# Graph attention and mixture-of-experts kernel: two residual products of the second graph layer moved into its attention, value weights split there, another tile order in the norms

**Profile.** One profiled execution on the slowest core, in us unless ns is written; L12 is line 12 of the kernel. 1 busy time (PEld: TensorE's weight loads), 2 busy tenths in 40 slices (PEclk: granted clock), 3 DMA queues, 4 the chain that ended last, 5 costly groups with the idle time before them and its releaser, 6 DMA issues.

```text
span 1156.7 us, 19050 instructions
## 1 busy us (share of the span) xinstructions
PE 1051.2 (91%) x6176; PEld 658.3 (57%) x6177; DVE 743.6 (64%) x1327; ACT 559.0 (48%) x741; POOL 193.5 (17%) x182
## 2 busy tenths in 40 slices
PE   5998768999969699999989669999999999999997
PEld 3555457745746476556677525555555555555554
DVE  6677768793545554528988588971116988989511
ACT  2677556500331124428873446861116877878411
POOL 2000000092005513108000120201001210204000
PEclk9999979999979899997999679999999999999999
DMA  8300010021500830011012659991004999999300
GB/s 300 98 0 1 31 78 1 1 92 53 127 0 2 174 56 1 1 39 68 2 42 96 216 207 375 353 359 33 6 18 157 395 358 390 364 375 375 118 16 3
DMA packets 92144, 155.60 MB, mean 135 GB/s; under 512 B 36388, under 2 KB 36468, under 8 KB 92095
## 3 DMA queue, kind: packets, MB, share of 16 engines
q1 hardware_dynamic: 89694, 149.20, 37.2%
q0 software_dynamic: 2400, 5.77, 1.4%
HBM read 153.21 MB, written 7.77 MB: 139 GB/s over the span
## 4 chain that ended last, share of the span: by engine, by line
PE 76%; DVE 12%; issue 4%; DMA 3%; ACT 3%; DVEq 1%; POOL 1%; SPq 0%; ACTq 0%; POOLq 0%
PE psum L1397 32%; PE psum L1617 17%; PE psum L1592 16%; PE psum L1386 2%; PE psum L1434 2%; PE psum L1601 2%; DMA low<-in_x_dram 1%; DMA low<-in_L_ffn_W_dram 1%; DVE area L1267 1%; PE psum L1513 1%; PE psum L1588 1%; DVE low L1078 1%; DVE low L1079 1%; PE psum L1449 1%; ACT low L866 1%
## 5 line engine op out<-in xcount | busy, mean ns | idle before, releaser
L1267 DVE TENSOR_TENSOR area<-low,area 128x1536 f16<-128x1536 f32 x144 | 245.7, 1753 | 12.4 <-ACT area L911 11.9
L1397 PE MATMUL psum<-area,low 128*125 128x512 f16 (+4 forms) x1116 | 245.6, 381 | 4.6 <-DVE low L1254 2.6
L1592 PE MATMUL psum<-area,low 128*128 128x512 f16 x972 | 220.5, 381 | 0.0
L1617 PE MATMUL psum<-area,low 128*128 128x384 f16 x1296 | 219.2, 327 | 0.0
L911 ACT ACTIVATE area<-low 128x1536 f16<-128x1536 f32 x138 | 200.4, 1484 | 33.6 <-DMA low<-in_L_ffn_W_dram 27.1
L1397 PE MATMUL psum<-area 125*128 125x64 f16 (+10 forms) x1452 | 199.0, 291 | 8.2 <-DVE area L1238 3.7
L1397 PEld LDWEIGHTS psum<-area,low 128*125 128x125 f16 (+2 forms) x1116 | 143.4, 141 | 101.6 <-issue 60.7
L1617 PEld LDWEIGHTS psum<-area,low 128*128 128x128 f16 x1296 | 127.3, 98 | 80.6 <-issue 1.7
L1397 PEld LDWEIGHTS psum<-area 125*128 125x128 f16 (+3 forms) x1452 | 129.0, 124 | 61.8 <-issue 12.7
L1592 PEld LDWEIGHTS psum<-area,low 128*128 128x128 f16 x972 | 95.5, 98 | 113.7 <-issue 2.7
L922 ACT ACTIVATE low<-psum 128x512 f32<-128x512 f32 x54 | 31.9, 591 | 160.8 <-PE psum L1592 157.7
(11 more groups left out here) (223 smaller groups left out, 1204.9 us busy)
## 6 DMA issues: line engine op xcount, KB each, us to landing
low<-in_L_ffn_W_dram SPq DMA_DIRECT2D x144, 768.0 KB, 8.0
area<-in_L_gnn_W_dram SPq DMA_DIRECT2D x2, 3072.0 KB, 12.0
area<-in_L_gnn_Wr_dram SPq DMA_DIRECT2D x2, 3072.0 KB, 16.3
area<-in_L_ffn_Wv_dram SPq DMA_DIRECT2D x6, 384.0 KB, 6.4
area<-in_L_ffn_Wq_dram SPq DMA_DIRECT2D x6, 384.0 KB, 6.3
area<-in_L_ffn_Wk_dram SPq DMA_DIRECT2D x6, 384.0 KB, 6.8
area<-in_L_ffn_Wp_dram SPq DMA_DIRECT2D x2, 1152.0 KB, 7.2
low<-in_x_dram SPq DMA_DIRECT2D x5, 375.0 KB
```

The costliest lines, as they stand in the source:

```text
L1267: dve.tensor_tensor(low_, raw_view(u), high_, ALU.subtract).then_inc(low_ok, 1)
L1397: ins = pe.matmul(place(name)[0:parts, at:at + w], left(q), right(q)[:, at:at + w], start=(q == 0), stop=(q == k - 1))
L1592: ins = pe.matmul(psum[:, (c % 2) * BANK:(c % 2 + 1) * BANK], ht[x_][:, k, :], w1_s[c][w_][:, k, :], start=False, stop=(k == KD - 1 and x_ ...
L1617: ins = pe.matmul(psum[:, (4 + q) * BANK:(4 + q) * BANK + D // 2], hidT[c % 2][x_][:, j, :], w2_s[c][w_][:, j, q * D // 2:(q + 1) * D // 2 ...
```

**Timings so far.**

| | before |
|---|---|
| median of 3 runs | 1158.85 us (1154.31 to 1162.18) |
| the profiled execution's own time | 1158.79 us |
| its span in the trace | 1156.7 us |
| TensorE matmuls busy | 1051.2 us, 91% |
| VectorE busy | 743.6 us, 64% |
| ScalarE busy | 559.0 us, 48% |
| GpSimd busy | 193.5 us, 17% |
| mean granted TensorE clock | 0.957 |

**Reference program.**

```python
x = x + gnn(_layernorm(x), edge_index, ...)
x = x + ffn(_layernorm(x)[None], ...)[0]

def gnn(x, ...):                                  # 625 nodes, 768 wide
    h = gat_conv(x, edges, W1, ..., heads=4)      # 4 x 256
    h1 = relu(layer_norm(h, g1, be1)) + (x @ Wr1 + br1)
    h = gat_conv(h1, edges, W2, ..., heads=1)     # 1 x 768: the second graph layer
    return layer_norm(h, g2, be2) + (h1 @ Wr2 + br2)   # h1 @ Wr2: the residual product

def gat_conv(x, edges, W, a_src, a_dst, b, heads):
    xl = x @ W
    e = leaky_relu(alpha_src[src] + alpha_dst[dst], 0.2)
    alpha = softmax of e over the edges of each dst
    return segment_sum(xl[src] * alpha, dst) + b

def ffn(x, ...):
    h = _ln(x)                                    # q, k, v = h @ Wq, h @ Wk, h @ Wv
    x = x + causal_attention(q, k, v) @ Wp + bp
    h2 = _ln(x)
    return x + moe_top1(h2)                       # 8 experts, 768 -> 3072 -> 768
```

**Patch.** The plan puts `res2` 0 and 1 right after the source row of layer 2. TensorE computes the first 512 columns of `res2` 0 ahead of the source row, the rest of it and `res2` 1 behind it; ScalarE empties both to `res2_early`, in SBUF, at step 2 of the attention. The split of the value weights moves: its high part on ScalarE to just ahead of the attention, its low part on VectorE to step 3. SyncE loads `x` when all scores have passed through the mask, in parts of 112 and 13 rows, and then `Wq`. `NORM_ORDER` and VectorE's order after the attention are changed.

```diff
-NORM_ORDER = (("res2", 0), ("res2", 1), ("hT", 0), ("res2", 2), ("V", 0), ("hT", 1), ("res2", 3), ("hT", 2),
-              ("res2", 4), ("V", 1), ("hT", 3), ("V", 2), ("hT", 4), ("V", 3), ("V", 4))
+EARLY_RES2 = 2
+NORM_ORDER = (("res2", 2), ("hT", 0), ("res2", 3), ("hT", 1), ("V", 0), ("hT", 2), ("res2", 4), ("hT", 3), ("V", 1),
+              ("V", 2), ("hT", 4), ("V", 3), ("V", 4))
...
                 plan.append((("src_row", layer, 0), "A"))
+                if layer == 2:
+                    plan += [(("res2", t), "A") for t in range(EARLY_RES2)]
...
+        res2_early = [A(0, KD * D + t * D, D, P) for t in range(EARLY_RES2)]
...
             load_heads(staged[:, 0:KD * D], Wv, wv_in)
-            done(sp, ("agg", 2, T - 1))
-            for t in range(T):
-                sp.dma_start(total[:, t, :], x[t * P:(t + 1) * P, :]).then_inc(x2_in, 16)
+            sp.wait_ge(neg_ok, (HEADS + 1) * T)
+            for t in range(T):
+                for r0, r1 in ((0, 112), (112, P)):
+                    sp.dma_start(total[r0:r1, t, :], x[t * P + r0:t * P + r1, :]).then_inc(x2_in, 16)
...
                     xl2_copy(T - 1)
+                    weights_high(wv_in, staged[:, 0:KD * D], wv_parts)
...
+                    if layer == 2 and i == 2:
+                        for t in range(EARLY_RES2):
+                            done(act, ("res2", t))
+                            emptied_by(("res2", t), act.activation(res2_early[t], place(("res2", t), D, P), ACT.Copy,
+                                                                   scale=1.0 / SCALE_UP))
...
-            done(act, ("agg", 2, T - 1))
-            weights_high(wv_in, staged[:, 0:KD * D], wv_parts)
...
+                    if layer == 2 and i == 3:
+                        weights_low(1, staged[:, 0:KD * D], wv_parts)
...
-            weights_low(1, staged[:, 0:KD * D], wv_parts)
-
-
-            dve.wait_ge(x2_in, 16 * T)
+
+
+            dve.wait_ge(x2_in, 32 * T)
 
             def residual_norm(t):
-                done(dve, ("res2", t))
-                emptied_by(("res2", t), dve.scalar_tensor_tensor(
-                    out=total[:, t, :], in0=place(("res2", t), D, P), scalar=1.0 / SCALE_UP, in1=total[:, t, :],
-                    op0=ALU.mult, op1=ALU.add))
+                if t < EARLY_RES2:
+                    was_emptied(dve, ("res2", t))
+                    link(dve.tensor_tensor(total[:, t, :], res2_early[t], total[:, t, :], ALU.add))
+                else:
+                    done(dve, ("res2", t))
+                    emptied_by(("res2", t), dve.scalar_tensor_tensor(
+                        out=total[:, t, :], in0=place(("res2", t), D, P), scalar=1.0 / SCALE_UP, in1=total[:, t, :],
+                        op0=ALU.mult, op1=ALU.add))
+                    was_emptied(dve, ("res2", t))
                 dve.wait_ge(epi_b, T + t + 1)
-                was_emptied(dve, ("res2", t))
...
-            for t in (0, 1):
-                residual_norm(t)
+            residual_norm(0)
+            residual_norm(1)
             hT_lows(0)
             residual_norm(2)
-            V_low(0)
             hT_lows(1)
             residual_norm(3)
+            V_low(0)
             hT_lows(2)
             residual_norm(4)
+            hT_lows(3)
+            weights_low(2, staged[:, 0:KD * D], wq_parts)
             V_low(1)
-            weights_low(2, staged[:, 0:KD * D], wq_parts)
-            hT_lows(3)
...
+                    if i == 0 and behind:
+                        behind()
...
-            graph_attention(2, 1, D, xl2)
             pe.wait_ge(g_low, 2)
+            by_h1("res2", 0, wr2_parts, 0, BANK, False)
+
+            def early_residuals():
+                by_h1("res2", 0, wr2_parts, BANK)
+                for t in range(1, EARLY_RES2):
+                    by_h1("res2", t, wr2_parts)
+
+            graph_attention(2, 1, D, xl2, early_residuals)
```

More of the change, by code:

```diff
@@ L170, in gnn_moe_kernel @@
         wv_parts, wk_parts, wp_parts = (parts(s, KD * D) for s in (0, 1, 1))
+        res2_early = [A(0, KD * D + t * D, D, P) for t in range(EARLY_RES2)]
+        assert KD * D + EARLY_RES2 * D <= SW
         wq_parts = [T_[:, q * KD * D // 2:(q + 1) * KD * D // 2].bitcast(F16) for q in range(2)]
@@ L761, in graph_high, with weights_high @@
                 act.activation(high_low[0], staged, ACT.Copy, scale=SCALE_UP).then_inc(g_high, 1)
+            def weights_high(loaded, whole, high_low):
+                act.wait_ge(loaded, 16 * KD)
+                act.activation(high_low[0], whole, ACT.Copy, scale=SCALE_UP).then_inc(w_high, 1)
             for layer, heads in ((1, HEADS), (2, 1)):
@@ L808, in V_high @@
                 act.activation(Vt[0][:, t, :], place(("V", t), D, P), ACT.Copy, scale=1.0 / SCALE_UP).then_inc(part_high, 1)
-            def weights_high(loaded, whole, high_low):
-                act.wait_ge(loaded, 16 * KD)
-                act.activation(high_low[0], whole, ACT.Copy, scale=SCALE_UP).then_inc(w_high, 1)
-            done(act, ("agg", 2, T - 1))
-            weights_high(wv_in, staged[:, 0:KD * D], wv_parts)
             act.wait_ge(small_in, 80)
@@ L1066, in source_diagonals, with weights_low @@
                 ins.then_inc(row_ok, 1)
+            def weights_low(n, whole, high_low):
+                dve.wait_ge(w_high, n)
+                dve.scalar_tensor_tensor(out=high_low[1], in0=whole, scalar=SCALE_UP, in1=high_low[0], op0=ALU.mult,
+                                         op1=ALU.subtract).then_inc(w_low, 1)
             def graph_attention(layer, heads, width, agg, bias_row, behind=None):
@@ L1149, in _ @@
             normal2(T - 1)
[L1151 to L1154, removed]
             def hT_lows(t):
@@ L1388, in turn, with product @@
                 ins.then_inc(made, 1)
-            def product(name, k, left, right, width, parts):
-                free(pe, name)
-                at = 0
+            def product(name, k, left, right, width, parts, first=0, whole=True):
+                if first == 0:
+                    free(pe, name)
+                at = first
                 while at < width:
@@ L1399, in product @@
                     at += w
-                ins.then_inc(made, 1)
+                if whole:
+                    ins.then_inc(made, 1)
             pe.wait_ge(bounds_v, 1)
@@ L1438, in _, with graph_attention @@
                 pe.matmul(high, zero16[:, 0:P], zero16[:, 0:N - BANK], start=False, stop=True).then_inc(made, 1)
-            def graph_attention(layer, heads, width, xl):
+            def graph_attention(layer, heads, width, xl, behind=None):
                 n_, before_ = heads * T, 0 if layer == 1 else HEADS * T
@@ L1465, in _, with by_h1 @@
             pe.wait_ge(g_low, 1)
-            def by_h1(name, t, high_low):
+            def by_h1(name, t, high_low, first=0, width=D, whole=True):
                 product((name, t), 3 * KH, lambda k: h1T[PARTS[k % 3][0]][:, k // 3, t * P:(t + 1) * P],
-                        lambda k: v3(high_low[PARTS[k % 3][1]], KH)[:, k // 3, :], D, P)
+                        lambda k: v3(high_low[PARTS[k % 3][1]], KH)[:, k // 3, :], width, P, first, whole)
             for t in range(T + 1):
```

**Effect.** New time over old: 0.9837, so faster.

| | before | after |
|---|---|---|
| median | 1158.34 us (4 runs, 1154.31 to 1162.18) | 1140.99 us (4 runs, 1140.20 to 1141.50) |
| ratio to before | | 0.9837, 95% interval 0.9816 to 0.9857 |
| the profiled execution's span | 1156.7 us | 1138.1 us |
| TensorE matmuls busy | 1051.2 us, 91% | 1045.4 us, 92% |
| VectorE busy | 743.6 us | 743.4 us |

A forecast was written before the change was run, and what follows sets the result against it. TensorE was taken to bound the kernel apart from two holes; 8.2 us up to hT 0 plus 7.8 us behind it gave 16.0, less about 1 for small waits: 1144 us, range 1139 to 1151.

The forecast's parts named there:

- The first hole: TensorE's idle time around layer 2's source row, before the first aggregation: filled with residual products, first aggregation 2.7 us later than before.
- The load of x: Before hT 0, behind the last aggregation: the 17 us load begins some 20 us earlier and is hidden.
- something that fits into slack: The value weights' split during the attention: fits slack of ScalarE and VectorE; last aggregation ends near 377 instead of 374.2.
- The next limit: GpSimd's four 1.8 us passes after the last aggregation: hT 0 14.6 us behind it, TensorE idle 6.8 us instead of 9.9.
- one product fewer behind hT 0: TensorE's work after hT 0: one residual product fewer remains there, gaining another 7.8 us.
- The margin of 1 us for small waits: Taken off the 16.0 us sum: about 1 us for small waits, with no new hole above 1 us expected.
- The strongest way to the other side: Weight split and copies stall the attention, norms of over 7 us per tile become the limit; gain lost, time 1161.
- some us: Norms after the attention: the new order leaves each some us of slack, so no new hole above 1 us.

**Why the forecast held, point by point.**

The forecast was 1144 us, from 1139 to 1151; the kernel took 1141.0. The main cause of the gain is idle time of TensorE that went in the stage between the end of the second layer's xl2 products and the last value products: its waits there fell from 21.6 to 8.6 us, and the stage from 123.3 to 107.2 us, 16.1 of the 17.4 us between the medians. The remaining 3.2 us of the stage are matmuls that ran at a higher granted clock, 0.95 on average instead of 0.90. What lies outside the stage is not explained by the edits.

**The first hole is filled for a small delay.** The forecast said that the first aggregation would begin 2.7 us later while 15.6 us of products were done. It began 2.4 us later, counted from the end of xl2. That the two agree so well is in part luck: products and source row took 16.9 us instead of the 18.2 counted, because the source row's 12 matmuls took 1.3 us in the chain, at the full clock, and not 2.6; and what follows them took 1.5 us and not 0.5, because ScalarE copied the second product to SBUF ahead of the transposed probabilities. The value weights' split and the two copies to SBUF held the attention up very little: TensorE waited 0.4 us for ScalarE's transposed probabilities, and from the first aggregation to the evacuation of the last it took 34.3 us instead of 35.0.

**The load of x was the first thing that held the norms, and it is hidden.** Put back behind the last aggregation, in parts of 125 rows as before, it cost 9.0 us at hT 0 (the transposes of the first normed tile) and 10 us in the time, 1152.6 us against 1142.5 for the changed kernel on another chip. The forecast put this down to the start alone, 20 us earlier (it was 19.3). The change also loads x in parts of 112 and 13 rows instead of 125, and with them the DMA engines moved 265 GB/s instead of 126. Start and parts were only put back together, so it is not shown that the earlier start is what hides the load; by an estimate from the rates, either alone would hide most of it. The early load, however, does not work alone: with the value weights' split back in its old place hT 0 came 6.2 us later and the kernel took 1151.2 us. The forecast named the load and passed over the split as something that fits into slack. Before, it lay beneath the wait for x; without that wait it stands ahead of the first norm on VectorE.

**The next limit is GpSimd; here the size was off.** The forecast gave hT 0 14.6 us after the last aggregation and TensorE 6.8 us of idle time; it was 16.0 and 8.2. (Its terms, 3.8 us to the passes, 7.2 of passes and 3.4 of roots and norm, add up to 14.4.) The term that was too small is the four scaling passes, counted at 1.8 us each as they run alone: they took 8.8 us and not 7.2. Rows of both engines show why, from the timeline of the changed kernel:

```profile
381.29 2.08 DVE L984 TENSOR_SCALAR area<-area,smalls 125x768 f32<-125x768 f32 x1 [1.07 <-POOL smalls L579]
383.03 2.00 POOL L604 TENSOR_TENSOR area<-area 125x768 f32<-125x768 f32 x1
383.29 2.56 DVE L1181 TENSOR_TENSOR low<-area,low 125x768 f32<-125x768 f32 x1
384.99 2.51 POOL L603 TENSOR_TENSOR area<-area 125x768 f32<-125x768 f32 x1
385.88 2.44 DVE L1189 TENSOR_TENSOR low<-area,low 125x768 f32<-125x768 f32 x1
387.58 2.40 POOL L604 TENSOR_TENSOR area<-area 125x768 f32<-125x768 f32 x1
```

With the wait for x gone, VectorE's additions for the first norm run at the same time as GpSimd's passes, and both get slower: 2.4 to 2.6 us instead of 0.96, and 2.0 to 2.5 instead of 1.8. With GpSimd's passes over tiles 3 and 4 cut to two columns VectorE's passes were back at 0.68, 0.95 and 0.96 us, hT 0 came 4.7 us sooner and the kernel took 1138.6 us against 1142.5. So the passes, through both engines, make 4.7 us of the remaining 8.2; with them cut, 3.5 us of idle time are left, for the chain of additions, statistics and roots itself. GpSimd as the limit is only half the story: VectorE's slowed additions and the statistics behind them ended 0.4 us before GpSimd's last pass. The Trainium skill, page SBUF — State Buffer, section Who interferes with whom, says that "a DVE instruction with two SBUF inputs contends with a GpSimd instruction that reads SBUF". By that rule the additions and the weights' split suffer (the split took 4.95 us alone and 6.55 beside GpSimd's pass), and the evacuations from PSUM (1.02 us) do not; the traces agree in all three, and also in the statistics, which read one SBUF operand and take 1.02 us either way. The normalisation is slowed too, 2.08 us beside GpSimd's pass and 0.68 without it, though a single SBUF tensor is its input, so in these traces two inputs in SBUF are not the only case.

**The order is part of the gain.** The forecast counted 7.8 us for "one product fewer behind hT 0" without saying that this needs a product in front of it. With the old order TensorE idled 16.0 us ahead of hT 0 and the kernel took 1153.3 us: the stage was 9.4 us longer. Moving the products without the new order even loses: with the load of x and the value weights' split early and the old order, the stage took 111.8 us with the products in their old place and 116.7 us with two of them moved ahead, and the kernel 1149.3 and 1153.3 us. VectorE's new order also takes the low part of hT 3, which V 3 needs, ahead of the query weights' split instead of behind it, and the wait of 1.1 us that TensorE had there is gone.

**The parts do not add up, and need not.** With the products put back and load and split early the kernel took 1149.3 us, and the stage 111.8. So load and split bring 11.5 us of the stage's gain, and early products and order together 4.6: the products alone lose 4.8, and the order then wins 9.4. But taken out one at a time from the changed kernel, in the stage, the load costs 9.6 us, the order 9.4, the split 6.1 and the products 4.6. The sum, 29.7 us, is far above 16.1, since each part is worth most once the others have uncovered it. The products bring 4.6 and not 15.6, because with them in their old place TensorE would have been busy in what is now the hole.

**The clock was not counted.** TensorE's first product behind hT 0 took 9.27 us instead of 7.80, at a mean granted clock of 0.80 between 393.4 and 404.1 us, after a hole at 0.64. With the products put back there was no hole, and hT 0 took 0.64 us instead of 1.51. Together this is 2.3 us, of which the kernel before had paid 1.7 at the same place (1.51 us too, and 14.45 us for a product and a V that take 7.80 and 5.85 at the full clock). So the hole costs 0.7 us more than before, and the filled first hole gives back more: ahead of the aggregations the source row took 1.30 us in the chain instead of 2.60, and the first aggregation 6.71 instead of 7.50. Over the stage the matmuls were busy 3.2 us less. The Trainium skill, page TensorE: Matmul & The Clock Gate, section What's actually happening, gives two states of the clock, 1.2 and 2.4 GHz, the low one after idling. The trace agrees: the six transposes of an hT took 1.51 us behind the hole, at a granted clock of 0.50, and 0.64 us behind a product, at 1.00.

**The margin of 1 us for small waits was not needed, and the sum gained on other stages.** No hole above 0.4 us besides the known one. The stage gave 16.1 us where the terms summed to 16.0: up to hT 0 7.9 us instead of 8.2, since the longer wait for GpSimd was nearly made up by a delay 0.3 us smaller and by aggregations 0.8 us faster, and behind hT 0 8.2 us instead of 7.8. That the errors cancel so well is luck. The causal attention, 198.8 us in both profiles of the changed kernel and 199.9 before, adds 1.1. Its granted clock between 500 and 560 us was 0.94, and 0.89 in the 60 us at the same place before; why the clock differed is not shown. The expert part differs by 4.1 us between two executions of the same kernel whose compared landmarks up to there agree to 0.02 us, so the 2.9 us that it seems to give in the first pair of profiles prove nothing.

**The strongest way to the other side did not come about.** It was that the norms' chain of over 7 us per tile becomes the limit. The chain is as long as said (hT 0 waits on it, and for tiles 1 to 3 VectorE ended one norm every 7.2 to 8.0 us), but behind hT 0 TensorE stands in the chain of waits without a break, since a product or two lies between one hT and the next. The timeline gives its slack: the normed tiles 1 to 4 were ready 3.6, 2.1, 2.5 and 5.6 us before TensorE took up their hT, which is the "some us" of the forecast.

**What to carry to other kernels.**

Work moved into an early hole pays only where it uncovers nothing later (here the move alone lost 4.8 us in the stage): look at what ends the wait at the place that the work leaves, and have something else ready to run there. Ahead of a long wait for a transfer, list all that was hidden beneath it, with the durations that it will have side by side and not alone; here it was GpSimd's scaling and VectorE's additions. When one edit changes both when a transfer starts and how it is cut, undo the two separately. And take effects of parts by undoing them one at a time, and don't add them.

**What the runs showed of the hardware.**

- Some VectorE passes and GpSimd's element-wise passes over SBUF slow each other: an fp32 addition of 125x768 with both operands in SBUF took 0.95 us alone and 2.4 to 2.6 us beside GpSimd's, a normalisation 0.68 and 2.08 us. A GpSimd pass of 1.8 us took 6.5 us beside a VectorE pass over 128x4608, itself 6.56 us instead of 4.95. VectorE's statistics and its evacuations from PSUM kept their 1.02 us.
- What a hole cost TensorE in clock did not grow with its length: behind holes of 3.5, 8.2 and 17.2 us the granted clock was 0.50 in the first transposes, and the following product of 7.80 us took 9.83, 9.27 and 9.95 us. Behind the hole of 9.9 us in the kernel before, a product and a V lost only 0.8 us together.
- A load of 625x768 fp32 into tiles of 125 partitions moved 126 GB/s with the DMA engines busy for 0.32 of the time in parts of 125 rows, and 265 GB/s at 0.95 in parts of 112 and 13 rows.
- Two executions of one kernel agree to 0.02 us at the compared landmarks from 325 to 631 us and then part by 4.1 us in the loop whose weights stream from HBM.
